# Products of zeros in TensorE's longer waits, and an earlier projection in the second attention

## The chip, the cores and the metric

The kernel runs on 8 cores of one Trainium2 chip. Each core does the whole network on 2 of the 16 sequences of 256 tokens, with no exchange between cores. The metric is the device time of one execution in microseconds, that of the slowest core. Cores 0 to 3 are one die, cores 4 to 7 the other.

## The reference

Eight blocks follow each other on x, each with a residual and a layernorm behind it. Cut to what matters:

```python
x = ln(x + latent_rope_attention(x))      # a0: scores between the 16 heads of one token
x = ln(x + moe_gelu(x))                   # f0: 8 experts of 256, top 2, router is a small MLP
x = ln(x + attention(x))                  # a1: prenorm, latents, 16 heads of 64, softmax over 256
x = ln(x + moe_rms(x))                    # f1: 2 shared + 8 routed experts of 512, sigmoid router
x = ln(x + mamba(x))                      # m2: selective scan, 256 channels x 16 states
x = ln(x + moe_silu(x))                   # f2: 1 shared + 8 routed experts of 512
x = ln(x + window_attention(x))           # a3: each token and its 2 predecessors
x = ln(x + fp4_mlp(x))                    # f3: blockwise FP4 of weights and activations
```

In a1, `h = layernorm(x)`, `c_q = h @ w_down_q.T`, `c_kv = h @ w_down_kv.T`, and queries, keys and values are projected up from these latents. In m2, `h = exp(d_t*A)*h + d_t*x_t*B_t` and `y = h @ C_t` for every token in turn.

## The kernel before

All data of a core stay on chip: 512 tokens as X (token-major, 4 tiles of 128) and, turned, as XH and XL, the high and the low part of x. A product in full precision is three products of halves (`mm3`, lines 60 to 66): weights high by XH, weights low by XH, weights high by XL. Weights come by DMA one stage ahead and are split into high and low by ScalarE or VectorE and GpSimd.

A stage is a set of five programs, one for each engine, written out by hand in the order in which the engine runs them; they wait for each other by semaphores. TensorE enters a stage when SyncE, GpSimd and ScalarE have ended the one before (`pe.wait_ge(made, 3)` in `run`), and then waits for the high and low parts of x (`pe_high`, `pe_low`). A stage ends with `Tail`: statistics on VectorE, a power on GpSimd, the normalisation on VectorE, two transposes on TensorE, the copy to XH on ScalarE and the subtraction to XL on VectorE.

`keep_running(bank, n)` (line 343, its product is line 346) lets TensorE multiply a tile of zeros, `still`, n times, into a bank that nobody reads. It has no wait of its own: what stands behind it on TensorE starts when these n are issued and its own semaphore has come. The kernel before has 394 such products: at the start, in waits of the first attention, and at the ends of stages.

The places that the change touches:
- a0 (`head_attention`): TensorE sums four sets of scores, blends two of them and projects each sequence.
- f0, f1, f2 (`mixture`): hidden products of expert tiles run LAG = 3 tiles ahead of the outward ones; `outward(0)` comes behind `hidden(3)`, and waits for the low part f_hl of the activated tile.
- a1 (`latent_attention`): for each of the two sequences the down-projection (a_wdh, a_wdl) into one bank, then ScalarE copies the latents' high part (a_C, L1469), VectorE subtracts for the low part (L1714), and up-projections, maxima (L1576), turned maxima (L1584), scores and weighing follow in a pipeline of steps c.
- m2 (`selective_scan`): products with x_proj (L1947), dt_proj (L1952), broadcasts of B and C (L1961, L1964), products with the diagonal D (L1972), then 32 steps of scan on VectorE (L2059), product on GpSimd (L1887), sum on TensorE (L1981).
- a3 (`window_attention`): scores of heads (L2183, L2185), sums turned (L2196), inverses turned (L2202), output product (L2209).

## Time and profile before

| | |
|---|---|
| time, median of 3 runs | 470.65 us (470.65 to 471.87) |
| the profiled execution | 471.5 us |
| its span, slowest core | 469.7 us; the eight cores 464.3 to 469.7 |
| PE busy | 421.2 us (90%), 2358 products |
| DVE busy | 384.6 us (82%) |
| ACT, POOL busy | 233.9 us (50%), 202.8 us (43%) |

The second part of its page cuts the span in 40 slices of 11.7 us; a digit is the busy share in tenths, and PEclk the granted clock of TensorE in tenths of 2.4 GHz:

```profile
PE   8998999879999998989999985988878999987993
DVE  5987398777988866389999789999977999869895
PEclk9998899998999999999999996799999999999798
```

The stages follow each other from left to right; a new one starts on TensorE near 51, 91, 201, 269, 355, 418 and 439 us of core 4. In a row of the timeline the first number is the start, the second how long the group took; in brackets stands how long the engine had stood idle and who released it.

### The profile page before, as it was taken

What the parts mean: (1) busy time and instruction counts of PE and PEld (TensorE: products, weight loads), DVE (VectorE), ACT (ScalarE), POOL (GpSimd) and SP (SyncE); (2) the same over time, 40 slices, a digit from 0 to 9 for tenths busy, and PEclk for the clock granted to TensorE, in tenths of its full rate; (3) what the DMA queues carried; (4) which work ended last, traced back from release to release, by engine and by line L of the source; (5) the groups of instructions that cost most, each with busy time, mean ns of one, the idle gap of its engine ahead of it and who ended that gap; (6) DMA issues with size and microseconds to landing.
All of it is one profiled execution on the core that took longest, in us unless ns stands there. A gap on an engine that the chain in (4) does not pass through costs nothing.

```text
span 469.7 us, 6898 instructions; the slowest of 8 cores (464.3 to 469.7 us)
## 1 busy us (share of the span) xinstructions
PE 421.2 (90%) x2358; PEld 319.7 (68%) x2358; DVE 384.6 (82%) x761; ACT 233.9 (50%) x411; POOL 202.8 (43%) x188
## 2 busy tenths in 40 slices
PE   8998999879999998989999985988878999987993
PEld 6876667758889897968888742322246788875773
DVE  5987398777988866389999789999977999869895
ACT  3350685134345433478887276555516777523120
POOL 2875035244444441523664340777742466422101
PEclk9998899998999999999999996799999999999798
DMA  6850300050000000027230060000002230000000
GB/s 160 241 149 2 89 1 1 4 191 1 0 1 1 3 1 17 29 91 179 91 103 0 1 181 0 1 0 0 1 0 91 90 114 5 0 1 1 2 1 22
DMA packets 11131, 21.97 MB, mean 47 GB/s; under 512 B 3060, under 2 KB 5784, under 8 KB 11032
## 3 DMA queue, kind: packets, MB, share of 16 engines
q1 hardware_dynamic: 10440, 18.76, 13.3%
q0 software_dynamic: 512, 2.62, 2.1%
q8 instruction: 19, 0.31, 0.3%
q14 instruction: 16, 0.13, 0.1%
q10 hardware_dynamic: 144, 0.15, 0.1%
HBM read 21.26 MB, written 0.26 MB: 46 GB/s over the span
## 4 chain that ended last, share of the span: by engine, by line
PE 57%; DVE 24%; ACT 8%; issue 5%; DMA 3%; POOL 2%; POOLq 1%; SPq 1%; DVEq 0%; ACTq 0%
DVE m_h L2059 6%; PE bank L1617 6%; PE bank L62 5%; PE bank L66 5%; PE bank L63 5%; ACT bank L1926 4%; PE bank L346 4%; PE bank L1024 4%; PE bank L1025 4%; PE bank L1028 4%; PE bank L607 3%; PE bank L1576 2%; DMA f_rank<-in_f_rank 2%; PE bank L1602 2%; PE bank L1650 2%
## 5 line engine op out<-in xcount | busy, mean ns | idle before, releaser
L1249 DVE TENSOR_TENSOR f_hl<-bank,f_hh 128x512 fp32r<-128x512 f32 x92 | 63.0, 688 | 3.6 <-ACT f_hh L983 1.2
L926 POOL TENSOR_TENSOR f_w_l<-f_w_in,f_w_h 128x1024 fp32r<-128x1024 f32 (+1 forms) x19 | 41.2, 2166 | 47.5 <-ACT f_w_h L949 47.5
L346 PE MATMUL bank<-still 128*128 128x256 bf16 x394 | 53.8, 293 | 1.1 <-POOL still L386 1.1
L1887 POOL TENSOR_TENSOR m_hc<-m_h,m_cs 128x512 f32<-128x512 f32 x31 | 39.4, 1271 | 23.8 <-DVE m_h L2059 23.8
L1240 DVE CAST f_hh<-bank 128x512 fp32r<-128x512 f32 x66 | 45.4, 689 | 3.6 <-ACT bank L972 2.0
L346 PEld LDWEIGHTS bank<-still 128*128 128x128 bf16 x394 | 40.8, 105 | 11.0 <-issue 2.5
L1981 PE MATMUL bank<-m_hc,idF 128*128 128x512 f32 x64 | 37.0, 670 | 9.9 <-POOL m_hc L1887 9.9
L1454 POOL TENSOR_TENSOR a_up_in<-a_up_in 128x256 f32<-128x256 f32 x32 | 24.0, 762 | 48.5 <-DVE a_up_in L1723 48.3
L936 POOL TENSOR_TENSOR f_acc<-f_acc,f_tmp 128x512 f32<-128x512 f32 x20 | 25.9, 1294 | 41.5 <-DVE f_tmp L1211 41.5
L62 PE MATMUL bank<-f_hh,f_w_h 128*128 128x512 f32 x92 | 38.0, 413 | 4.7 <-DVE f_hl L1249 4.6
L2059 DVE TENSOR_TENSOR_SCAN m_h<-bank,m_dbu 128x512 f32<-128x512 f32 x32 | 38.7, 1212 | 0.0
L972 ACT ACTIVATE bank<-bank 128x512 f32<-128x512 f32 x52 | 30.1, 584 | 17.2 <-PE bank L1028 17.1
L66 PE MATMUL bank<-f_hl,f_w_h 128*128 128x512 f32 x92 | 36.2, 393 | 0.0
L63 PE MATMUL bank<-f_hh,f_w_l 128*128 128x512 f32 x92 | 36.0, 392 | 0.0
L1926 ACT ACTIVATE bank<-m_delta,m_a 128x510 f32<-128x510 f32 x32 | 22.1, 690 | 25.9 <-DVE m_h L2059 23.6
L972 ACT ACTIVATE bank<-bank,f_b 128x512 f32<-128x512 f32 x40 | 26.2, 660 | 11.4 <-PE bank L1028 10.8
L1476 ACT ACTIVATE a_pt<-bank 128x512 f32<-128x512 f32 x32 | 18.7, 594 | 26.4 <-PE bank L1602 26.4
L1617 PE MATMUL bank<-a_va,a_pt 128*128 128x65 f32 x256 | 30.9, 275 | 0.0
L1981 PEld LDWEIGHTS bank<-m_hc,idF 128*128 128x128 f32 x64 | 10.1, 195 | 29.9 <-POOL m_hc L1887 28.0
L1617 PEld LDWEIGHTS bank<-a_va,a_pt 128*128 128x128 f32 x256 | 29.8, 192 | 0.9
L1734 DVE TENSOR_REDUCE a_negm<-bank 128x2 f32<-128x512 f32 x32 | 22.1, 689 | 6.7 <-PE bank L1576 6.1
L1723 DVE TENSOR_TENSOR a_up_in<-bank,a_cs 128x512 f32<-128x512 f32 x32 | 21.2, 686 | 5.9 <-PE bank L1550 5.8
(377 smaller groups left out, 1096.1 us busy)
## 6 DMA issues: line engine op xcount, KB each, us to landing
f_w_in<-in_f_w SPq DMA_DIRECT2D x19, 512.0 KB, 5.2
a_up_in<-in_a_up SPq DMA_DIRECT2D x5, 512.0 KB, 7.1
f_w_in<-in_f_w SPq DMA_DIRECT2D x8, 256.0 KB, 4.7
f_sel<-in_f_sel POOLq DMA_DIRECT2D x3, 512.0 KB, 9.0
m_sel<-in_m_sel POOLq DMA_DIRECT2D x1, 1024.0 KB, 11.0
a_fw_in<-in_f_w SPq DMA_DIRECT2D x1, 576.0 KB, 5.2
a_cs<-in_a_cs SPq DMA_DIRECT2D x2, 256.0 KB, 7.7
a_wout<-in_a_wout SPq DMA_DIRECT2D x1, 512.0 KB, 12.0
```

What stands on the lines that cost most here:

```text
L62: nc.tensor.matmul(out, wh, xh, start=start, stop=False)
L63: nc.tensor.matmul(out, wl, xh, start=False, stop=False)
L66: return nc.tensor.matmul(out, wh, xl, start=False, stop=stop)
L346: self.nc.tensor.matmul(bank[:, 0:T], self.still[:, 0:P], self.still[:], start=True, stop=True)
L926: pool.tensor_tensor(w_l[:, e % WR, :], w_in[:, e % RAW, :], w_h[:, e % WR, :].bitcast(F32), ALU.subtract).then_inc(w_low, 1)
L972: act.activation(hidden, hidden, act_fn, bias=b1[:, k:k + 1] if biases else 0.0).then_inc(h_act, 1)
L1240: v.tensor_copy(hh[:, k % HR, :], hidden).then_inc(h_high, 1)
L1249: v.tensor_tensor(hl[:, k % HR, :], hidden, hh[:, k % HR, :].bitcast(F32), ALU.subtract).then_inc(h_split, 1)
L1617: m = nc.tensor.matmul(out, pt[:, n % NP, k * T + t * P:k * T + (t + 1) * P], va[:, k, h, :], start=(k == 0), stop=(k == KC - 1))
L1926: act.activation(after_first(dA[q % RA]), after_first(delta[:, k, :]), ACT.Exp, scale=am[:, k, n:n + 1]).then_inc(dA_done, 1)
L1981: nc.tensor.matmul(ps[bY[k]][:], self.idF[:], hc[:, q % RC, :], start=False, stop=(n == NST - 1)).then_inc(sum_done, 1)
L2059: v.tensor_tensor_scan(h[:, q % RH, :], dA[q % RA], dbu[:, q % RD, :], 0.0, ALU.mult, ALU.add).then_inc(h_done, 1)
```

## The change

It changes how often and where `keep_running` is called. Its calls are moved into waits within the stages: one in a0, one or two in each mixture, five calls in a1, in m2 a call of 34 and calls of 24 and 11 instead of 12 and 12, five calls in a3. At the stage ends there are fewer: 6 instead of 9 in a0, 0 instead of 15 in f0, 6 instead of 8 in f1, m2 and f2. In all there are 507 instead of 394. In a1 the down-projection is written out: both high products of a sequence first and then the two low ones, with zeros between them for the second sequence.

```diff
@@ -654,13 +654,14 @@
                     sum_scores(n)
                 blend(0)
                 project(0)
+                self.keep_running(bA[0], 6)
                 blend(2)
                 self.keep_running(bA[0], 14)
                 project(1)
                 tail[0].pe(pe)
                 self.keep_running(bA[0], 20)
                 tail[1].pe(pe)
-                self.keep_running(bA[0], 9)
+                self.keep_running(bA[0], 6)
 
             def vector(dve, ahead):
                 load.vector(dve)
@@ -1103,8 +1104,10 @@
                         if k == NU + 1:
                             pe.wait_ge(gbc_kept, NR)
                         tail[k - NU].pe_residual()
-                    if rms and k == LAG:
-                        self.keep_running(ps[bO[1]], 6)
+                    if k == LAG:
+                        self.keep_running(ps[bO[1]], {"mlp": 9, "sigmoid": 14, "logits": 12}[router])
+                    if rms and k == LAG + 1:
+                        self.keep_running(ps[bO[1]], 5)
                     if k >= LAG:
                         outward(k - LAG)
                     if k == NU - 1:
@@ -1134,7 +1137,8 @@
                         m.then_inc(tail[s].xt_ps, 1)
                     else:
                         tail[s].pe(pe)
-                self.keep_running(ps[bH[0]], 15 if latent else 8)
+                if not latent:
+                    self.keep_running(ps[bH[0]], 6)
 
             def vector(dve, ahead):
                 v = nc.vector
@@ -1529,16 +1533,23 @@
                 for i in range(S):
                     cols = slice(i * T, (i + 1) * T)
                     given.pe_high(pe, [i])
-                    for r in range(2):
-                        w = slice(r * P, (r + 1) * P)
-                        m = mm3(nc, ps[bLAT[i]][:, r * T:(r + 1) * T], wdh[:, w], wdl[:, w], hh[:, cols], hl[:, cols],
-                                low_ready=None if r else lambda: given.pe_low(pe, [i]))
+                    downs = [(slice(r * P, (r + 1) * P), ps[bLAT[i]][:, r * T:(r + 1) * T]) for r in range(2)]
+                    for r, (w, out) in enumerate(downs):
+                        nc.tensor.matmul(out, wdh[:, w], hh[:, cols], start=(r == 0), stop=False)
+                        nc.tensor.matmul(out, wdl[:, w], hh[:, cols], start=False, stop=False)
+                    if i:
+                        self.keep_running(ps[bM], 4)
+                    given.pe_low(pe, [i])
+                    for r, (w, out) in enumerate(downs):
+                        m = nc.tensor.matmul(out, wdh[:, w], hl[:, cols], start=False, stop=(r == 1))
                     m.then_inc(c_ps, 1)
                 pe.wait_ge(given.tail[S - 1].x_done, 1)
                 pe.sem_inc(entered, 1)
 
                 def project(g, r):
                     i, j = divmod(g, NJ)
+                    if g == r == 0:
+                        self.keep_running(ps[bM], 6)
                     if r == 0 and j == 0:
                         pe.wait_ge(cl_done, i + 1)
                     if g >= 1:
@@ -1664,6 +1675,8 @@
                         maximum(x, 0)
                     if 0 <= g < NG:
                         scores(g)
+                    if 0 <= x < 2:
+                        self.keep_running(ps[bST[0]], 5)
                     if 0 <= x < NG:
                         maximum(x, 1)
 
@@ -1679,6 +1692,7 @@
                         if projected_early(c + 1):
                             project(c + 1, n)
                     if batch_at(c) is not None and not weighed_at(c):
+                        self.keep_running(ps[bST[0]], 7)
                         turn_maxima(batch_at(c))
                     for i, k, half in values_at(c):
                         values(i, k, half)
@@ -1942,7 +1956,7 @@
                 pe.sem_inc(entered, 1)
                 ahead(pe)
                 for k in range(NCH):
-                    self.keep_running(ps[bC[1]], 12)
+                    self.keep_running(ps[bC[1]], (24, 11)[k])
                     pe.wait_ge(xt_done, k + 1)
                     m = nc.tensor.matmul(ps[bDBL][:], xp_w[:, k, :], xt[:, k, :], start=(k == 0), stop=(k == NCH - 1))
                 m.then_inc(dbl_ps, 1)
@@ -1968,6 +1982,7 @@
                 broadcast(1)
                 pe.wait_ge(sz_done, NCH)
                 pe.wait_ge(diag_done, NCH)
+                self.keep_running(ps[bY[0]], 34)
                 for k in range(NCH):
                     nc.tensor.matmul(ps[bY[k]][:], diag[:, k, :], xt[:, k, :], start=True, stop=False)
                 for q in range(NQ):
@@ -1994,7 +2009,7 @@
                 self.keep_running(ps[bB[0]], 12)
                 for s in range(S):
                     tail[s].pe(pe)
-                self.keep_running(ps[bB[0]], 8)
+                self.keep_running(ps[bB[0]], 6)
 
             def vector(dve, ahead):
                 v = nc.vector
@@ -2177,6 +2192,7 @@
                     xh, xl = self.XH[:, s * T:(s + 1) * T], self.XL[:, s * T:(s + 1) * T]
                     mm3(nc, bB[s][:, 0:T], wh[:, 2 * D:], wl[:, 2 * D:], xh, xl).then_inc(v_ps[s], 1)
                 pe.sem_inc(entered, 1)
+                self.keep_running(bD[0], 6)
                 for s in range(S):
 
                     pe.wait_ge(prod_done[s], 1)
@@ -2191,18 +2207,22 @@
                 self.keep_running(bD[0], 14)
                 for s in range(S):
 
+                    if s:
+                        self.keep_running(bC[0], 6)
                     pe.wait_ge(den_done[s], 1)
                     for t in range(KC):
                         mm = nc.tensor.matmul(bD[s][:, t * H:(t + 1) * H], den[s][:, t * P:(t + 1) * P], self.idF[:, 0:P:DH],
                                               start=True, stop=True)
                     mm.then_inc(dent_ps[s], 1)
                 for s in range(S):
+                    self.keep_running(bC[0], (5, 2)[s])
                     pe.wait_ge(rec_done[s], 1)
                     for t in range(KC):
                         mm = nc.tensor.matmul(bD[s][:, T + t * P:T + (t + 1) * P],
                                               recw[s][:, t, :, :].rearrange("p h d -> p (h d)"), self.idF[:],
                                               start=True, stop=True)
                     mm.then_inc(rec_ps[s], 1)
+                self.keep_running(bC[0], 6)
                 for s in range(S):
                     pe.wait_ge(on_done[s], 1)
                     for t in range(KC):
```

The end of f0 and the start of a1 on TensorE, before (L346 are the zeros, the others the down-projection of the two sequences, high and low):

```order
L346 MATMUL bank<-still 128x256 x15
L322 UNCONDITIONAL_BRANCH
L62 MATMUL bank<-XH,a_wdh 128x256
L63 MATMUL bank<-XH,a_wdl 128x256
L66 MATMUL bank<-XL,a_wdh 128x256
L62 MATMUL bank<-XH,a_wdh 128x256
L63 MATMUL bank<-XH,a_wdl 128x256
L66 MATMUL bank<-XL,a_wdh 128x256
L62 MATMUL bank<-XH,a_wdh 128x256
L63 MATMUL bank<-XH,a_wdl 128x256
L66 MATMUL bank<-XL,a_wdh 128x256
L62 MATMUL bank<-XH,a_wdh 128x256
```

and with the change (lines 1538, 1539 and 1544 are the same products with a_wdh and a_wdl):

```order
L322 UNCONDITIONAL_BRANCH
L1538 MATMUL bank<-XH,a_wdh 128x256
L1539 MATMUL bank<-XH,a_wdl 128x256
L1538 MATMUL bank<-XH,a_wdh 128x256
L1539 MATMUL bank<-XH,a_wdl 128x256
L1544 MATMUL bank<-XL,a_wdh 128x256 x2
L1538 MATMUL bank<-XH,a_wdh 128x256
L1539 MATMUL bank<-XH,a_wdl 128x256
L1538 MATMUL bank<-XH,a_wdh 128x256
L1539 MATMUL bank<-XH,a_wdl 128x256
L346 MATMUL bank<-still 128x256 x4
L1544 MATMUL bank<-XL,a_wdh 128x256 x2
```

L322 is the seam of the two stages. The 15 zeros ahead of it are gone, the low products (with XL) stand behind both high ones of their sequence, and 4 zeros stand ahead of the second sequence's low ones.

The second step of a1's pipeline on TensorE, before (L1549 and L1550 project up, L1576 are products for the maxima, L1584 turns them, L1564 and L1565 are values):

```order
L1549 MATMUL bank<-a_C,a_UH 128x256
L1550 MATMUL bank<-a_C,a_UL 128x256
L346 MATMUL bank<-still 128x256 x6
L1576 MATMUL bank<-a_KH,a_QH 128x256 x4
L1584 MATMUL bank<-idF,a_negm 128x128 x2
L1564 MATMUL bank<-a_UH,a_C 128x512
```

and with the change (L1587, L1595, L1575 and L1576 are the same products):

```order
L1560 MATMUL bank<-a_C,a_UH 128x256
L1561 MATMUL bank<-a_C,a_UL 128x256
L346 MATMUL bank<-still 128x256 x6
L1587 MATMUL bank<-a_KH,a_QH 128x256 x2
L346 MATMUL bank<-still 128x256 x5
L1587 MATMUL bank<-a_KH,a_QH 128x256 x2
L346 MATMUL bank<-still 128x256 x7
L1595 MATMUL bank<-idF,a_negm 128x128 x2
```

The two waits between the maxima and their turn now have 5 and 7 zeros in them. The row of 6 was there before.

The end of a3 on TensorE, before (L2190 is the bias, L2196 turns the sums a_den, L2202 the inverses, L2209 is the output product):

```order
L2190 MATMUL bank<-a_bo,a_one_row 128x256
L346 MATMUL bank<-still 128x256 x14
L2196 MATMUL bank<-idF,a_den 128x16 x4
L2202 MATMUL bank<-idF,a_recw 128x128 x4
L2209 MATMUL bank<-a_wo,a_on 128x128 x4
L346 MATMUL bank<-still 128x256 x16
```

and with the change:

```order
L2206 MATMUL bank<-a_bo,a_one_row 128x256
L346 MATMUL bank<-still 128x256 x14
L2214 MATMUL bank<-idF,a_den 128x16 x2
L346 MATMUL bank<-still 128x256 x6
L2214 MATMUL bank<-idF,a_den 128x16 x2
L346 MATMUL bank<-still 128x256 x5
L2221 MATMUL bank<-idF,a_recw 128x128 x2
L346 MATMUL bank<-still 128x256 x2
L2221 MATMUL bank<-idF,a_recw 128x128 x2
L346 MATMUL bank<-still 128x256 x6
L2229 MATMUL bank<-a_wo,a_on 128x128 x4
L346 MATMUL bank<-still 128x256 x16
```

Each group of small products is now divided by sequence, with zeros ahead of each part.

## Rows read from the trace of the kernel before

**Rows 1.** Spans and mean granted clock of the cores
```profile
core 4: 469.7 us, clock 0.964
```

**Rows 2.** Windows of core 4: stretch, length, PE, PEld, DVE, ACT, POOL busy, PEclk
```profile
98.00:112.00 14.00, 11.71 (x74) 9.75 (x76) 9.71 (x16) 6.86 (x13) 5.90 (x9) 0.88 0.22 68
...
292.00:340.00 48.00, 40.41 (x82) 12.87 (x82) 48.00 (x57) 26.51 (x42) 34.96 (x28) 0.93 0.00 1
...
432.00:440.00 8.00, 7.15 (x37) 5.82 (x38) 6.46 (x25) 0.00 (x0) 1.39 (x2) 0.57 0.01 2
```

**Rows 3.** The same window of core 3
```profile
98.00:112.00 14.00, 12.04 (x98) 10.16 (x96) 11.46 (x22) 7.37 (x15) 6.70 (x9) 1.00 0.06 14
```

**Rows 4.** Timeline of core 4, TensorE in the second attention: start, length, instruction
```profile
98.20 0.50 PE L1576 MATMUL bank<-a_KH,a_QH 64*128 64x256 f32 x2 [0.78 <-DVE a_negm L1734]
...
104.14 0.44 PE L1584 MATMUL bank<-idF,a_negm 128*128 128x128 f32 x2 [0.98 <-DVE a_negm L1734]
```

**Rows 5.** Timeline of core 4, the last attention
```profile
431.91 1.56 PE L2202 MATMUL bank<-idF,a_recw 128*128 128x128 f32 x8 [0.60 <-DVE a_recw L2241]
...
434.32 2.07 PE L2209 MATMUL bank<-a_wo,a_on 128*128 128x128 f32 x8 [0.85 <-DVE a_on L2249]
435.57 0.50 DVE L357 BATCH_NORM_STATS2 a_stats<-bank 128x6 f32<-128x128 f32 x2 [0.98 <-PE bank L2209]
```

**Rows 6.** Chain of waits, core 4: start, length, what
```profile
89.50 1.64 PE bank L346 x15
...
272.55 7.71 DMA f_rank<-in_f_rank
```

**Rows 7.** Timeline of core 4, zeros at the first mixture's end
```profile
85.29 1.91 PE L346 MATMUL bank<-still 128*128 128x256 bf16 x16
```

**Rows 8.** Timeline of core 4, TensorE in the first attention
```profile
33.94 0.71 PE L632 MATMUL bank<-a_wout,a_ot 128*128 128x128 f32 x4
...
35.47 3.72 PE L614 MATMUL bank<-a_prod,idF 128*128 128x256 f32 x16 [0.82 <-DVE a_prod L709]
...
44.07 1.22 PE L632 MATMUL bank<-a_wout,a_ot 128*128 128x128 f32 x4
```

**Rows 9.** Timeline of core 4, start of the scan's stage
```profile
268.89 0.38 ACT L158 ACTIVATE XH<-bank 128x256 fp32r<-128x256 f32 x1 [0.42 <-PE bank L163]
...
269.48 0.48 PE L62 MATMUL bank<-XH,m_wh 128*128 128x512 f32 x1
...
275.49 1.13 PE L1947 MATMUL bank<-m_xt,m_xp_w 128*128 128x512 f32 x2 [1.63 <-ACT m_xt L1901]
...
284.51 0.62 PE L1964 MATMUL bank<-m_bc,m_sel 64*128 64x512 f32 x1
...
294.50 3.78 PE L1981 MATMUL bank<-m_hc,idF 128*128 128x512 f32 x4 [1.79 <-POOL m_hc L1887]
```

**Rows 10.** Timeline of core 4, outward products of the first and third mixture
```profile
59.26 0.50 PE L62 MATMUL bank<-f_hh,f_w_h 128*128 128x512 f32 x1 [1.25 <-DVE f_hl L1249]
...
360.48 0.50 PE L62 MATMUL bank<-f_hh,f_w_h 128*128 128x512 f32 x1 [1.52 <-DVE f_hl L1249]
```

**Rows 11.** Timeline of core 3, second attention's first product and next stage's
```profile
88.14 0.36 PE L62 MATMUL bank<-XH,a_wdh 128*128 128x256 f32 x1
...
196.66 0.25 PE L62 MATMUL bank<-f_wrh,XH 128*128 128x8 f32 x1
```

**Rows 12.** Timeline of core 4, start of the second attention
```profile
89.54 0.56 ACT L1006 ACTIVATE XH<-bank,a_ln 128x256 fp32r<-128x256 f32 x1 [0.71 <-PE bank L1133]
...
90.89 0.36 PE L62 MATMUL bank<-XH,a_wdh 128*128 128x256 f32 x1
...
92.29 0.28 PE L66 MATMUL bank<-XL,a_wdh 128*128 128x256 f32 x1
92.52 1.75 DVE L1714 TENSOR_TENSOR a_C<-bank,a_C 64x256 fp32r<-64x256 f32 x4 [1.27 <-ACT a_C L1469]
```

**Rows 13.** Timeline of core 4, first product of the second mixture
```profile
200.68 0.25 PE L62 MATMUL bank<-f_wrh,XH 128*128 128x8 f32 x1
```

## The prediction

> **What bounds the kernel now.** I read the page first. In its second part the engines take turns at being full: the busy digits of PE are 9 through most of the mixtures and the second attention, those of DVE are 9 through the scan. The line PEclk dips near four places: the end of the first attention, the start of the second, the start of the scan, and the last attention. The chain of waits gives PE 57% and DVE 24% of the span, so TensorE is the engine to watch, but not in every stage.
>
> Then I took the stages one by one. The slowest core, core 4, has a span of 469.7 us [rows 1]. The granted clock averages 0.88 over 98 to 112 us on core 4, against 1.00 over the same stretch on core 3 [rows 2, 3]. In 432 to 440 us it is 0.57 [rows 2]: nearly all of that stretch runs at 1.2 GHz instead of 2.4. Ahead of both places TensorE stood in short waits close to each other: 0.78 and 0.98 us in the second attention [rows 4], 0.60 and 0.85 us in the last [rows 5]. These are the waits in which the change puts products of zeros.
>
> The scan is another case. The window 292 to 340 us has DVE busy 48.00 of 48 us [rows 2], with 28 steps of GpSimd in it, so a step takes 1.71 us and DVE sets it. Its start hangs on data, not on TensorE: the chain shows 7.71 us of DMA for f_rank on core 4 [rows 6].
>
> **What a product of zeros costs.** Sixteen of them take 1.91 us, with about 0.27 of that the length of one [rows 7]: (1.91 - 0.27) / 15 = 0.11 us each at 2.4 GHz, twice that at 1.2. The change has a net 113 more of them, 12.4 us of TensorE's time. They cost nothing where they end before the signal that TensorE waits for, and all they overrun where they don't.
>
> **The parts that cost or bring nothing on the path.**
> - First attention, 6 more before the second blend: 0.66 us in a wait of 0.82 [rows 8]. At the stage ends 9 become 6 and 8 become 6 (three times). There the products of the next stage start 0.21 us after ScalarE's copy of the high parts ends (268.89 + 0.38 = 269.27, start 269.48) [rows 9]. That is either the handover or the last zero; bounds 0 to -0.22 us each. I take 0, since such a distance is what a handover between engines looks like.
> - Mixtures: the 9 zeros in the first one stand ahead of an expert's outward product that hardly waits, and push it and the next hidden product back by up to 0.99 us. But the outward product behind those waits 1.25 us for DVE's f_hl [rows 10], so the delay is absorbed there; bounds 0 to +0.99, I take 0. In the third 12 x 0.11 = 1.32 us go into a wait of 1.52 us [rows 10]; in the second it is the same wait, with 6 zeros ahead of it so far and 14 from now on.
> - Scan: 12 more before x_proj in a wait of 1.63 us [rows 9]: 1.32, fits. One less before its second half: -0.11 us, but on core 4 the DMA is later. The 34 zeros (3.7 us at 2.4 GHz, 7.5 at 1.2) stand between the first broadcasts, which end at 285.1, and the products with the diagonal; the first sum starts only at 294.50 [rows 9]. DVE sets the pace, so I take 0 for clock and zeros. On cores whose DMA lands early it may be some tenths of a microsecond less; they aren't the slowest.
>
> **Term 1, the clock in the second attention: -1.27 us.** Here two cores are the experiment. From the first product with a_wdh to the first of the next stage's routing, core 3 takes 196.66 - 88.14 = 108.52 us, core 4 200.68 - 90.89 = 109.79 [rows 11, 12, 13]. Their work is the same, and core 3 had its clock at 1.00 where core 4 had not. With 5, 5 and 7 zeros in these waits (0.55, 0.55, 0.77 us; the waits are 0.78 to 0.98 [rows 4], and the middle one repeats the first) I expect core 4 to look like core 3. Bounds: 0, if the clock falls all the same, and -1.7: 0.12 of 14 us is 1.7 us of clock lost, all of it on the path.
>
> Beside this stands a rule of the Trainium skill ("TensorE: Matmul & The Clock Gate", "Part 1: The HAM clock gate"): what is watched runs free of the program, so that one kernel meets its slow products at other places from execution to execution. The trace agrees in kind, cores 3 and 4 differ. By that rule the slowest core of a timed execution may be one that had nothing to lose here, and the sum would be 0.8 instead of 2.1 us.
>
> **Term 2, the second attention projects its first sequence at once: -0.3 us.** The 15 zeros at the end of the first mixture stand in the chain with 1.64 us [rows 6]. They don't all come back: TensorE may enter only when ScalarE has drained, and its last copy ends at 89.54 + 0.56 = 90.10 [rows 12]; with the 0.21 us of [rows 9] that is 90.3 instead of 90.89. The twelve products are 0.127 us apart ((92.29 - 90.89) / 11). The first six are done 0.59 earlier, so DVE's first two subtractions start at 91.93 instead of 92.52. The second sequence has four products, 4 zeros (0.44) and its two low ones: the last starts at 90.3 + 11 x 0.127 + 0.44 = 92.14, 0.15 earlier than 92.29. Then ScalarE copies (0.65) and DVE's last two subtractions run from 93.1 to 94.0, where before all four (1.75) ended at 94.27. So -0.3 us; bounds 0 (an entry that waits for more) and -0.59 (the whole shift). The 6 zeros ahead of the first up-projection end at 92.9, about when its input is ready.
>
> **Term 3, the clock in the last attention: -0.5 us.** The output product of the first sequence starts at 434.32 and DVE stands 0.98 us before its statistics [rows 5]. Four such products of 128x128 take 0.71 us at 2.4 GHz and 1.22 us at 1.2 (both in the first attention) [rows 8]: -0.51. The inverses ahead of them (1.56 us for two sequences) lie beside DVE's sums over the heads, so their clock is free. The zeros: 6, 6, 5 + 2 and 6, at most 0.66 us each, into waits of 0.60 and 0.85; the 5 (0.55) just fit. Bounds: 0 to -1.0 (half of what the output products of both sequences take, 2.07).
>
> **Sum.** 1.27 + 0.3 + 0.51 = 2.1 us. The profiled execution took 471.5 us for its span of 469.7; less 2.1 is 469.4. It lies 0.85 above the median of 470.65, and from that I get 468.55, say 468.5 (-0.45%). A measurement of this kernel tells about 0.3%, 1.4 us, from no change.
>
> **The rivals.**
> - B, the gain of term 1 is missing in the slowest core: its time is then set by one that kept its clock, as core 3 does. For it: three mechanisms (clock, DMA, start) make a core slow, and only one is cured. Against: core 4 is the slowest and has the fall. Terms 2 and 3 remain: 470.65 - 0.8 = 469.8.
> - C, more: the scan's start on the DMA-bound cores, and the low clock at the end of the first attention, vary too; the latter isn't touched by the change on core 4 (20 zeros stand there in both), but if another core becomes the slowest, it is. About 1.4 more: 467.1.
> - D, slower: the 34 zeros fall into a stretch at 1.2 GHz and hold up the broadcasts of the scan. They then end at 285.1 + 7.5 = 292.6, and the two diagonal products, at the 3.78 us that two sums of the same shape take at 1.2 GHz [rows 9], at 296.4: the first sum is 1.9 us late, where the buffers allow about one step, 1.7. After that TensorE needs 3.78 us for two sums and some 0.9 for two broadcasts (0.62 for one with its end [rows 9]), where two steps of DVE take 3.42: 1.2 us lost for each pair as long as the clock is low. Over three pairs that is 0.2 + 3.6 = 3.8 us, less the 2.1 of the forecast +1.7: 472.3. From two pairs on it outweighs the gain. Against: TensorE would be busy without a break for 10 us, and in none of the mixtures, where it is, is the clock low.
> - E, the zeros don't hold the clock, only term 2 stays: 470.3. Against: at the end of the first mixture zeros fill the same kind of waits, and PEclk is 9 there.
>
> **How the numbers follow.** Forecast 0.60, its own range 467.6 to 469.2. B 0.20, C 0.08, D 0.05, E 0.07. Faster by over 0.3%: forecast and C, 0.68. Within: B and E, 0.27. Slower: D, 0.05. The range leaves out D and about the outer half of C: 466.9 to 470.4.
>
> **What would show it.** Clock 1.00 from 98 to 112 us on every core, and about 108.2 us from a_wdh to the next routing on all of them; the first such product 0.2 us behind ScalarE's copy; over 0.9 in the last attention, DVE's wait for the output product near 0.5 us; the end of the first attention and the mixtures as before. A fall of the clock after the first projections, or a scan with DVE idle, would make it wrong.

## The result, and the profile after

The changed kernel takes 469.47 us, median of 22 runs, against 470.68 in 22 runs of the kernel before: ratio 0.9971, 95% interval [0.9962, 0.9981]. One execution of each 22 was in a slower state of the chip (478.95 and 479.73 us), and the ratio leaves these two out. By the ratio the change is 1.4 us faster (0.29% of 470.68 is 1.36), by the two medians 1.2, where 2.1 were predicted. The profiled execution took 468.65 us, its slowest core 466.8 (before 471.5 and 469.7).

The second part of the page of the changed kernel, three of its lines:

```profile
PE   8998999899999998999999989988879999999893
DVE  4978498769988856389999689999977999969895
PEclk9999999999999999999999997799999999999999
```

Of the four dips of PEclk before, one is left in these digits: the start of the scan. (They round: a fall of the clock at 44.9 us on this core is too short to show in them; it is told below.) The windows of core 1, the slowest one, show the same (stretch, length, busy time of PE, PEld, DVE, ACT and POOL, clock, share of DMA, GB/s):

```profile
98.00:112.00 14.00, 13.56 (x106) 10.99 (x104) 10.87 (x19) 8.07 (x16) 6.67 (x9) 1.00 0.14 42
280.00:292.00 12.00, 10.51 (x44) 6.43 (x44) 11.80 (x21) 7.67 (x12) 1.38 (x2) 0.72 0.00 0
292.00:340.00 48.00, 41.62 (x82) 13.30 (x82) 47.80 (x57) 26.51 (x42) 35.38 (x28) 0.93 0.00 1
...
428.00:436.00 8.00, 6.17 (x50) 4.98 (x49) 7.22 (x26) 0.00 (x0) 1.91 (x3) 1.00 0.00 0
```

The first and the last row answer to [rows 2], where the clock was 0.88 and 0.57. In the scan VectorE is still full and the clock as before. The waits of [rows 4] look like this now, on TensorE of core 1:

```profile
95.85 0.50 PE L1587 MATMUL bank<-a_KH,a_QH 64*128 64x256 f32 x2
96.28 0.72 PE L346 MATMUL bank<-still 128*128 128x256 bf16 x5
97.13 0.50 PE L1587 MATMUL bank<-a_KH,a_QH 64*128 64x256 f32 x2
...
102.02 0.94 PE L346 MATMUL bank<-still 128*128 128x256 bf16 x7
103.07 0.44 PE L1595 MATMUL bank<-idF,a_negm 128*128 128x128 f32 x2
```

There is no bracket in them: nothing that the profile counts as idle is left where 0.78 and 0.98 us were. And the last attention's output products, which answer to [rows 5]:

```profile
431.96 1.16 PE L2229 MATMUL bank<-a_wo,a_on 128*128 128x128 f32 x8 [0.37 <-DVE a_on L2269]
432.71 0.50 DVE L357 BATCH_NORM_STATS2 a_stats<-bank 128x6 f32<-128x128 f32 x2 [0.47 <-PE bank L2229]
```

The eight products take 1.16 us instead of 2.07, and VectorE stands 0.47 us before its statistics instead of 0.98.

**Where the time went, stage by stage.** I took the start of each stage on TensorE from the traces of all eight cores and averaged the lengths. This table is worked out, not a view; the last three columns are experiments that are told below.

| stage (mean of 8 cores, us) | before | changed | second attention only | scan only | 8 at the scan's end |
|---|---|---|---|---|---|
| up to the first mixture | 49.2 | 48.8 | 49.3 | 49.8 | 48.9 |
| first mixture | 39.77 | 39.24 | 39.07 | 39.77 | 39.24 |
| second attention | 109.35 | 108.74 | 108.76 | 109.90 | 108.74 |
| second mixture | 68.80 | 68.74 | 68.73 | 68.80 | 68.73 |
| scan | 84.76 | 85.11 | 85.19 | 84.75 | 84.77 |
| third mixture | 63.26 | 63.17 | 63.15 | 63.27 | 63.15 |
| last attention | 25.1 | 24.5 | 25.1 | 24.9 | 24.5 |

The first row, from 47.5 to 51 us from core to core, is a matter of the clock at the first attention's end and the largest difference between cores. The second attention took 109.8 us on five cores before and 108.5 on three; now it takes 108.7 or 108.8 on all.

The time of an execution is that of its slowest core. So I also use the spans that are recorded for every timed run: the mean over the cores and runs, which is free of that selection, and the slowest core. Before, in the 29 runs of the first group of experiments: mean 467.13, slowest 469.18 on average. Changed: 465.59 and 467.65. Both are 1.5 us less; the two sets of runs need not stand on the same chip, and on one chip the spans of the kernel before averaged 466.4, so this difference is good to some tenths only.

### The profile page after: what moved, and what is told of

The parts are those of the page before. It is cut to its first block, busy times and chain, and to the rows that moved or that the text cites. A ratio compares the mean times of both kernels' runs of the same rounds, so it can differ in the third digit from the quotient of the medians.

```text
span 466.8 us, 7124 instructions; the slowest of 8 cores (464.0 to 466.8 us)
## 1 busy us (share of the span) xinstructions
PE 429.3 (92%) x2471; PEld 325.9 (70%) x2471; DVE 385.0 (82%) x761; ACT 234.1 (50%) x411; POOL 202.8 (43%) x188
## 4 chain that ended last, share of the span: by engine, by line
PE 49%; DVE 25%; ACT 8%; DMA 7%; issue 5%; SPq 2%; POOL 2%; POOLq 1%; another core or an unknown queue 0%; DVEq 0%; ACTq 0%
DVE m_h L2074 7%; PE bank L1628 6%; PE bank L62 5%; PE bank L63 4%; PE bank L66 4%; ACT bank L1940 4%; PE bank L1026 4%; PE bank L1025 4%; PE bank L1029 4%; DMA a_sel_in<-in_a_sel 3%; PE bank L1587 2%; DMA f_rank<-in_f_rank 2%; PE bank L346 2%; PE bank L1661 2%; DVE a_negm L1748 1%
## 5 line engine op out<-in xcount | busy, mean ns | idle before, releaser
L346 PE MATMUL bank<-still 128*128 128x256 bf16 x507 | 67.5, 286 | 2.5 <-DVE X L135 1.4
L346 PEld LDWEIGHTS bank<-still 128*128 128x128 bf16 x507 | 50.4, 103 | 15.2 <-issue 5.6
L1737 DVE TENSOR_TENSOR a_up_in<-bank,a_cs 128x512 f32<-128x512 f32 x32 | 21.1, 685 | 4.9 <-PE bank L1561 4.8
```

The source lines that it names most:

```text
L346: self.nc.tensor.matmul(bank[:, 0:T], self.still[:, 0:P], self.still[:], start=True, stop=True)
```

## The experiments

### Which part brings it

**The second attention's part alone**, in the kernel before:

```
+ projections of sequence 0 ahead of sequence 1; 4 and 6 zeros there
+ 5, 5 and 7 zeros in the waits of the scores
- 15 zeros at the first mixture's end (and 8 -> 6 at the other two)
```

> The kernel before with the second attention's part alone: its first sequence projected at once, 4, 6, 5, 5 and 7 zeros in its waits, and the fewer zeros at the mixtures' ends. Everything else as before. Theory P (each stage gains on every core what the two traces show, and the time follows the mean core rather than the one that was profiled): the second attention takes 108.7 us on all eight cores, with the granted clock at 1.00 in it, the first mixture up to it 39.2 instead of 39.8; the mean over the cores falls by 1.3 x 5/8 + 0.4 = 1.2 us, and the time is 469.5, ratio 0.9975. Theory Q (the slowest core's gain counts in full, and the change's other parts took some of it back): the time falls by 1.7 us, 469.0, ratio 0.9964. Theory R (the seam and not the zeros brings it): the clock still falls on some cores and these take 109.8 there.

Measured: 469.82 us, ratio 0.9969 [0.9955, 0.9983]; the attention takes 108.8 us on all cores without a fall of the clock in it, the first mixture 39.07. The mean core gained 0.96 us. The interval holds both P and Q. R needs a fall of the clock in the attention, and there is none on eight cores: R is out.

**The seam alone**, without any new zeros:

```
+ the projections' new order, and no 15 zeros at the first mixture's end
- the 4, 6, 5, 5, 7 zeros
```

> The kernel before with the seam's part alone: the 15 zeros at the first mixture's end gone (8 become 6 at the ends of the other two), the second attention's first sequence projected ahead of the second, but without the 4 and 6 zeros there and without those in its waits. Theory P (two separate terms): the first mixture up to the second attention takes 39.2 instead of 39.8 us, the attention still 109.8 on five cores or more, with the clock fallen at about 101; together 0.3 to 0.4 us less than before on each core, time 470.6, ratio 0.9992. Theory R (the order and the dropped zeros cure the clock as well): the attention takes 108.7 us and the clock stays at 1.00, ratio 0.9975. If the 15 zeros were what kept the clock up at the entry, it falls there and the stage takes longer than 110.

Measured: 470.32 us, ratio 0.9990 [0.9978, 1.0003]. The first mixture takes 39.07 us, the attention 109.8 to 109.9 on seven cores and 108.5 on one. The window 98 to 112 us of core 4 of this kernel, for comparison with the first row of the windows above:

```profile
98.00:112.00 14.00, 12.09 (x84) 10.03 (x83) 10.15 (x16) 7.23 (x15) 6.69 (x9) 0.88 0.12 29
```

So P holds in that the two terms are separate: the clock needs the zeros. In the traces the seam is worth more than the 0.3 to 0.4 us of P. From the first mixture's start to the second mixture's, a core without a fall took 148.27 us before (39.77 + 108.50) and takes 147.58 here: 0.69. With the zeros (the run before this one) it takes 147.84, and the traces show where the 0.25 goes. First this kernel, core 0, whose attention starts at 87.61:

```profile
88.89 0.40 PE L1539 MATMUL bank<-XL,a_wdh 128*128 128x256 f32 x2
89.25 1.75 DVE L1718 TENSOR_TENSOR a_C<-bank,a_C 64x256 fp32r<-64x256 f32 x4 [0.58 <-ACT a_C L1470]
...
91.68 0.39 PE L1553 MATMUL bank<-a_C,a_UH 128*128 128x256 f32 x1 [0.32 <-DVE a_up_in L1727]
```

Then the one with the second attention's zeros too, core 1, whose attention starts at 87.33:

```profile
88.61 0.61 PE L346 MATMUL bank<-still 128*128 128x256 bf16 x4
88.98 0.48 PE L1541 MATMUL bank<-XL,a_wdh 128*128 128x256 f32 x2
...
90.13 0.86 DVE L1725 TENSOR_TENSOR a_C<-bank,a_C 64x256 fp32r<-64x256 f32 x2 [0.30 <-ACT a_C L1470]
...
91.64 0.39 PE L1557 MATMUL bank<-a_C,a_UH 128*128 128x256 f32 x1 [0.54 <-DVE a_up_in L1734]
```

The second sequence's low products come 1.28 us after the start in the one and 1.65 in the other, and the up-projection that waits for VectorE 4.07 and 4.31. In between VectorE makes its four subtractions in one go (1.75 us) in the one, and in the other waits 0.30 us for the second sequence's copy on ScalarE, which the 4 zeros between the sequences have pushed back. By these rows they cost 0.24 us. (A kernel without these four was not run.) In the three kernels profiled without them (before, this one and the next) the clock fell there on 20 of 24 cores; in the eleven profiled with them on none of 88.

The timed spans do not show the seam's 0.69 us: on one chip the mean core took 467.02 us before and 467.00 with the seam alone, a difference good to about 0.3 us, and the slowest 469.07 and 468.60. In the profile of the seam alone the clock fell in the attention on seven cores instead of five, 0.3 us on the mean, and the scan's stage took 85.05 us instead of 84.76, another 0.3. Whether the seam brings these with it or one profile of each just differs is open.

**The scan's part alone**, in the kernel before, and **the scan's part undone**, in the changed one:

```
- keep_running(ps[bC[1]], 12)      # twice
+ keep_running(ps[bC[1]], (24, 11)[k])
+ keep_running(ps[bY[0]], 34)      # ahead of the diagonal's products
```

> The kernel before with the scan's part alone: 24 and 11 zeros ahead of x_proj instead of 12 and 12, and 34 ahead of the products with the diagonal. In the two profiles this stage took 84.2 to 84.6 us on four cores and 85.1 on the others before, and 84.9 to 85.6 on all after. Theory Z (the zeros cost it): the stage takes 85.0 to 85.5 us on all cores here too, and the time is 0.2 to 0.4 us longer, 470.9 to 471.1, ratio 1.0005 to 1.0009. Theory L (the load of f_rank came later by chance, or because the cores ran more in step): the cores that get f_rank early still take 84.2 to 84.6 us, ratio 0.9995 to 1.0005.

> The changed kernel with the scan's part undone: 12 and 12 zeros ahead of x_proj, none ahead of the products with the diagonal; all other parts of the change are in. Theory Z (the scan's zeros cost the early cores some tenths): the stage is back at 84.2 to 84.6 us on the cores whose f_rank lands early, the mean core gains 0.3 us on the changed kernel, time 469.1, ratio 0.9967. Theory L (loads, not zeros): the stage takes 84.9 to 85.6 us as in the changed kernel, time 469.4, ratio 0.9972. In both the output product of the last attention still comes early and that stage takes 24.5 us.

Measured: alone 470.39 us, ratio 0.9990 [0.9979, 1.0002], the stage 84.75 us on average (84.76 before). Undone 469.19 us, ratio 0.9966 [0.9955, 0.9978], the stage 85.10 on average (85.11 changed). So the zeros moved ahead of x_proj and the 34 cost nothing and bring nothing that can be told from the scatter between profiles, and the 0.3 us of Z are out. The 0.35 us by which the stage is longer on average in the changed kernel comes without them: the kernel with the second attention's part alone has it too, 85.19. What differs is how many cores get their load early and make the first step of the scan at 21.1 us into the stage instead of 22.0 to 22.4: four in the kernel before, two with the scan's part alone, one and one in the two kernels of the second attention, none in the changed one, three in another told below. The stage has three parts: up to the first step it takes 21.74 us on average before and 22.22 changed, from the first to the last step 52.79 and 52.78, behind it 0.12 us less. So the longer stage is a later first step, not a slower scan. Whether the shorter attention shifts it or chance does, these counts don't settle; but two kernels told below, which are the changed one up to here except for the zeros at the first attention's end (in one of them) and have the same zeros in the scan, took 84.76 and 84.77 us, so profiles of one such kernel can differ by as much.

Why do 34 zeros not hold the clock? TensorE of core 0 of the changed kernel at the start of the scan, where they stand:

```profile
275.54 1.98 PE L1966 MATMUL bank<-m_dbl,m_dt_w 32*128 32x512 f32 x4
278.93 0.79 PE L1975 MATMUL bank<-m_bc,m_sel 64*128 64x512 f32 x1 [1.41 <-DVE m_bc L2033]
...
280.93 6.14 PE L346 MATMUL bank<-still 128*128 128x256 bf16 x34
286.91 1.88 PE L1987 MATMUL bank<-m_xt,m_diag 128*128 128x512 f32 x4
```

The clock had fallen at 278.8, in the wait of 1.41 us ahead of them, so most of the 34 ran at 1.2 GHz: 6.14 us instead of 3.8. I moved them.

**The empty wait filled**:

```
+ keep_running(ps[bC[1]], 12)      # ahead of the wait for bc_low
- keep_running(ps[bY[0]], 34)
+ keep_running(ps[bY[0]], 16)
```

> The changed kernel with the zeros at the scan's start put elsewhere: 12 in TensorE's wait for the low parts of B and C (1.4 to 1.7 us, empty in both kernels), and 16 instead of 34 ahead of the products with the diagonal. Theory V (the 34 zeros come after the clock has fallen, so they run at 1.2 GHz in 6.1 us and don't stop a second fall): with the wait filled the first fall (at 277 to 281 us) is gone on most cores, those 4 broadcasts take 0.4 instead of 0.6 us each, and the scan itself 51.4 us on most; mean core 0.2 us less, ratio 0.9968. Theory L (the loads set this stage): 84.9 to 85.6 us as in the changed kernel whatever the clock does, ratio 0.9971.

Measured: 468.65 us, ratio 0.9952 [0.9939, 0.9964]. The same place on core 6:

```profile
277.37 1.48 PE L346 MATMUL bank<-still 128*128 128x256 bf16 x12
279.14 0.49 PE L1976 MATMUL bank<-m_bc,m_sel 64*128 64x512 f32 x1 [0.29 <-DVE m_bc L2034]
...
280.26 1.92 PE L346 MATMUL bank<-still 128*128 128x256 bf16 x16
282.02 1.88 PE L1988 MATMUL bank<-m_xt,m_diag 128*128 128x512 f32 x4
288.06 0.49 PE L1976 MATMUL bank<-m_bc,m_sel 64*128 64x512 f32 x1 [4.16 <-DVE m_dbu L2065]
```

The early fall is gone on all eight cores, as V said, and a later one came on all, in the long wait for VectorE (4.16 us here, 3.30 to 4.16 on the others) or up to 1.0 us behind it. The stage took 85.01 us on average: L is right about it, and V's shorter scan came only on one core. The time is 0.8 us better than the changed kernel's all the same; with five runs on another chip, and the stage unchanged, I don't ascribe that to the scan's zeros.

### What took a part of it back

In the profiles of the run without the scan's part and of the one told last, I met a fall of the clock that the kernel before did not have: as the third mixture starts. It is where the change makes 8 zeros 6, at the scan's end. I tried 8 and 2 there.

**8 zeros at the scan's end**, the rest as changed:

```
- self.keep_running(ps[bB[0]], 6)
+ self.keep_running(ps[bB[0]], 8)
```

> The changed kernel with one number back: 8 zeros instead of 6 at the end of the scan's stage. So far the clock fell at the start of the third mixture on 8 of 40 cores of the profiles of kernels with 6 there (1.0 to 2.7 us each), on none of 32 with 8. Theory F (the 2 dropped zeros let it fall): no fall on the eight cores, the scan's last step to the next routing 11.4 us instead of 11.2 where the clock kept up in both, the mean core as in the changed kernel within 0.1 us, but the slowest core of an execution about 0.5 us less: time 468.9, ratio 0.9960. Theory G (it is the wait of 0.87 us ahead of the transposes, and the 2 zeros don't matter): one or two cores fall, ratio 0.9971 or above.

Measured: 468.04 us, ratio 0.9961 [0.9948, 0.9973].

**2 zeros there**:

```
- self.keep_running(ps[bB[0]], 6)
+ self.keep_running(ps[bB[0]], 2)
```

> The changed kernel with 2 zeros instead of 6 at the end of the scan's stage. In the profiles so far the clock fell as the third mixture starts on 8 of 40 cores with 6 zeros there, and on none of 40 with 8. Theory F (what is dropped there lets it fall): it falls on four cores or more here, the third mixture takes 64.2 us or more on them, and the mean core is 0.4 us or more above the changed kernel's: time 470.0, ratio 0.998. From the scan's last step to the next routing it stays 11.2 us, as ScalarE's copy ends the wait and not the zeros. Theory G (chance, or another cause in those profiles): none to two cores, third mixture 63.2, ratio 0.996 to 0.997.

Measured: 470.34 us, ratio 0.9989 [0.9976, 1.0003]. With 2 the clock falls on four of eight cores, and the third mixture takes 65.9 us on three of them, 64.2 on the fourth, 63.2 on the rest. TensorE at that place, core 5 of this kernel:

```profile
350.36 0.44 PE L163 MATMUL bank<-idF,X 128*128 128x128 f32 x2 [0.44 <-DVE X L135]
350.63 0.38 PE L346 MATMUL bank<-still 128*128 128x256 bf16 x2
351.31 0.27 PE L62 MATMUL bank<-f_wrh,XH 128*128 128x8 f32 x1 [0.29 <-ACTq L320]
...
352.16 0.35 PE L62 MATMUL bank<-f_wrh,XH 128*128 128x8 f32 x1
```

and its windows from 345 us on:

```profile
345.00:352.00 7.00, 5.39 (x43) 4.42 (x41) 4.41 (x20) 0.77 (x2) 1.41 (x2) 0.99 0.00 0
352.00:356.00 4.00, 4.00 (x14) 3.52 (x14) 2.04 (x11) 1.68 (x3) 0.00 (x0) 0.50 0.71 264
```

The same place on core 6 of the kernel with 8, whose first routing product starts at 352.33 and not 351.31 us:

```profile
353.00:357.00 4.00, 4.00 (x25) 3.23 (x25) 2.71 (x14) 2.45 (x4) 0.00 (x0) 1.00 0.73 264
```

14 products against 25 in four microseconds. This is the dose over all profiles:

| zeros at the scan's end | cores with a fall at the third mixture's start |
|---|---|
| 8 | 0 of 40 |
| 6 | 8 of 40 |
| 2 | 4 of 8 |

The price of a fall is 1.1 or 2.7 us, the gain of 6 instead of 8 is 0.12 us: so much earlier comes the next routing behind the scan's last step (11.36 us with 8, 11.24 or 11.25 with 6 and with 2). These counts, and no fall on 24 cores where the wait ahead was filled and the 6 stayed (the next run and two told below), speak for F and against G. They are pooled over kernels that differ elsewhere too; in kernels that differ in this number alone there are 0, 0 and 4 falls on eight cores each with 8, 6 and 2. The changed kernel's own profile shows none, as would happen once in six times at one in five, so that it has them is inferred from the kernels made from it. The timed spans do not show what they cost with 6: the mean core's difference to before was 1.5 us with 8, 1.5 with 6 and 0.8 with 2, and the interval of the run with 8 holds the changed kernel's 0.9971. That 2 zeros cost time is shown, that 6 do is not.

**The scan's end filled**, so that 6 can stay:

```
- self.keep_running(ps[bB[0]], 12)        + self.keep_running(ps[bB[0]], 20)
- for s in range(S): tail[s].pe(pe)       + tail[0].pe(pe); keep_running(..., 3); tail[1].pe(pe)
```

> The changed kernel with the end of the scan's stage filled: 20 zeros instead of 12 ahead of the first transpose (TensorE stands 0.87 us there) and 3 between the two transposes (0.43 us); the 6 at the end stay. Theory F (fewer zeros at stage ends let the clock fall now and then as the third mixture starts: in the two runs before that had 6 there it fell on 4 of 16 cores and cost 1.0 to 2.7 us, in the profiles of three kernels with 8 on none of 24): the fall is gone on all eight cores, the third mixture takes 63.2 us on each, the mean core gains 0.2 us on the changed kernel and the spread between cores gets smaller; time 469.0, ratio 0.9960. Theory N (those falls have nothing to do with the stage end): they come as often, ratio 0.9970. If the zeros overrun TensorE's waits instead, the scan's stage gets 0.1 to 0.3 us longer on all cores.

Measured: 468.47 us, ratio 0.9941 [0.9925, 0.9956]: no fall there, no later start (11.24 us), and the slowest core on average only 1.07 us above the mean core, where the changed kernel has 2.06. These are few runs, and on another chip.

### The first attention's end

The largest difference between the cores is one that the change hardly touches. Core 1 of the changed kernel has it:

```profile
36.49 3.72 PE L614 MATMUL bank<-a_prod,idF 128*128 128x256 f32 x16 [0.71 <-DVE a_prod L710]
40.05 1.69 PE L346 MATMUL bank<-still 128*128 128x256 bf16 x14
43.13 0.70 PE L121 MATMUL bank<-X,idF 128*128 128x256 f32 x2 [1.38 <-DVE a_rope_t L729]
...
46.16 3.40 PE L346 MATMUL bank<-still 128*128 128x256 bf16 x20
49.39 0.38 PE L163 MATMUL bank<-idF,X 128*128 128x128 f32 x2
```

A wait of 1.38 us behind 14 zeros, the clock falls at 44.9, and now 20 zeros take 3.40 us: no bracket stands at the transpose at 49.39, it waited for the zeros and not for its data. **The zeros put elsewhere**:

```
- keep_running(bA[0], 14)     + keep_running(bA[0], 24)     # ahead of project(1)
- keep_running(bA[0], 20)     + keep_running(bA[0], 12)     # between the two transposes
```

> The changed kernel with the zeros at the first attention's end put elsewhere: 24 instead of 14 ahead of the second sequence's output product (TensorE stands 1.38 us there) and 12 instead of 20 between the two transposes. In every kernel so far the clock falls in 43 to 51 us on half of the cores, which then enter the first mixture at 49 to 51 us instead of 47.5 to 48.5: 20 zeros at 1.2 GHz take 3.4 to 4.3 us and hold up the second transpose by up to 1.9. Theory H (the wait that is left and the zeros at the low clock together make the slow cores): no core enters the first mixture after 49.5, the mean core gains 0.6 us, the slowest core of an execution 1 us or more: time 468.4, ratio 0.9950. Theory K (the fall comes from what the stage does earlier, and fewer zeros between the transposes let it come on more cores): the entries are no earlier than now, 47.5 to 51 us, ratio 0.997.

Measured: 468.32 us, ratio 0.9948 [0.9932, 0.9963]. Core 7:

```profile
39.27 2.78 PE L346 MATMUL bank<-still 128*128 128x256 bf16 x24
42.35 0.70 PE L121 MATMUL bank<-X,idF 128*128 128x256 f32 x2 [0.30 <-DVE a_rope_t L729]
...
44.77 1.47 PE L346 MATMUL bank<-still 128*128 128x256 bf16 x12
47.34 0.44 PE L163 MATMUL bank<-idF,X 128*128 128x128 f32 x2 [1.09 <-DVE X L135]
```

The cores enter the first mixture at 47.4 to 48.9 us, 48.15 on average (48.8 in the changed kernel). In all profiles with 14 and 20 the clock falls between 43 and 51 us on 38 of 88 cores; in the three with 24 and 12 on none of 24. On three of these 24 it fell earlier, at 35 to 40 us (on 22 of the 88 before), and they enter at 49.7 to 50.0. So H is right about this fall, and another stays. This run had three falls at the third mixture's start besides.

### The loads of the scan's stage

[Rows 6] had made f_rank the last thing at the scan's start; the chain of the changed kernel says it again:

```profile
269.45 8.19 DMA f_rank<-in_f_rank
```

**The small loads first**:

```
+ for dst, src in loads: sp.dma_start(...)      # moved ahead
  for e in range(RAW): sp.dma_start(w_in ...)
```

> The changed kernel with one swap in the set-up of all three mixtures: the small loads (wr, rank, biases, gains) are issued by SyncE ahead of the three experts' weights, not behind them. Theory S (the scan's start hangs on f_rank, the last of five loads): VectorE's rounding of f_wr runs before 10 us into the scan's stage on every core and the first step of the scan at 21.1 instead of 22.3 us; the stage takes 84.0 to 84.3 us, and the time falls by 0.8 to 1.0 against the changed kernel, 468.6, ratio 0.9955. Theory W (the experts' first weights then become what is waited for, as long as f_rank was): the stage stays at 85.0 to 85.4, ratio 0.9972. A loss of up to 0.5 us (ratio 0.998) would mean that the rounding of the experts' weights, which is longer than that of f_wr, starts later.

Measured: 470.72 us, ratio 0.9990 [0.9976, 1.0004]: neither S nor W, but a loss against the changed kernel. On the same chip the mean core took 466.35 us, and 465.77 in the changed kernel with the scan's part undone. Its profile has falls of the clock at the third mixture's start on three cores (2.7 us on one), and the stage itself took 84.67 us on average, 0.4 less. So it had to be tried with those falls cured.

### Together

**The three fillings together**, and **the three with the small loads first**:

> The changed kernel with three things together: 24 and 12 zeros at the first attention's end instead of 14 and 20, 12 in the wait for the low parts of B and C and 16 instead of 34 ahead of the diagonal's products, 20 and 3 zeros at the scan's end instead of 12 and none. Each alone brought the mean core 0.3 to 0.4 us below the changed kernel. Theory A (three separate causes, which add up): entries into the first mixture at 47.4 to 48.9 us, no clock fall at the third mixture's start, mean core span 464.6, slowest core 465.6, time 467.5, ratio 0.9930. Theory B (the slowest core is then set by the scan's stage, 83.8 to 85.6 us from core to core by its loads, and the three share one gain): 468.1, ratio 0.9942.

> The kernel with the three fillings, and the small loads ahead of the experts' weights in all three set-ups. With the swap alone the first step of the scan came at 21.1 to 21.6 us on four cores and at 22.0 to 22.8 on the others, and the stage took 84.7 us on the mean instead of 85.1; but that run had clock falls at the start of the third mixture on three cores, and its time was 1 us worse than the changed kernel's. Theory S (these falls took the swap's gain, and with the scan's end filled they don't come): the mean core 0.4 us below the kernel with the three fillings, ratio 0.9922. Theory W (the swap itself does harm, since the weights land later): clock falls or late weights at the third mixture again, ratio 0.995 or above.

Measured: the three fillings 467.08 us, ratio 0.9943 [0.9925, 0.9961]; with the small loads first 468.40, ratio 0.9962 [0.9948, 0.9976]. In one group of runs, on one chip, the mean core was 466.41 before, 464.36 with the fillings and 464.77 with the swap as well; the slowest 468.42, 465.40 and 466.63. The three fillings give 3.0 us at the slowest core against before there, about twice the 1.5 of the change. The ratio is B's 0.9942, but with six runs its interval holds A's 0.9930 too, so the time doesn't tell A from B. The swap does harm of its own, as W said: 1.2 us at the slowest core. One thing that it changes is seen on VectorE of core 1 of the kernel with it:

```profile
273.73 0.69 DVE L831 CAST f_w_h<-f_w_in 128x1024 fp32r<-128x1024 f32 x1 [1.08 <-DMA f_w_in<-in_f_w]
275.76 1.65 DVE L831 CAST f_w_h<-f_w_in 128x1024 fp32r<-128x1024 f32 x1 [1.33 <-DMA f_w_in<-in_f_w]
277.33 0.16 DVE L833 CAST f_wrh<-f_wr_in 128x8 fp32r<-128x8 f32 x1
```

The wait for f_rank has become one for the experts' weights, 1.08 and 1.33 us; the first step of the scan comes at 22.4 to 22.7 us on four cores and at 21.1 to 21.4 on the other four, where it was 22.0 to 22.4 on six and 21.1 on two. So the late cores got later by 0.3 us. That doesn't account for the loss: the stage took 84.63 us on average with the swap and 84.71 without, at most 85.29 and 85.52. The largest difference between the two profiles is up to the first mixture, 48.90 and 48.44 us, with two early falls of the clock against one. Where the swap costs its 1.2 us is not shown.

## Why the prediction was right and where it was not

The time (468.5 predicted, 469.47 measured) lies in the range, but 0.27 us above the forecast's own 467.6 to 469.2 and nearer to rival B's 469.8; the gain is two thirds of what was predicted. B rests on a slowest core that had kept its clock in the second attention, and in the profiles without the zeros only 4 of 24 cores did; what fell short stands in the steps below. Step by step:

- **Term 1, the clock in the second attention, -1.27.** Right in mechanism and size: clock 1.00 on all cores. Over the first mixture and the attention a core that had the fall took 149.6 to 149.7 us before and takes 147.98 now, a core that hadn't went from 148.27 to the same: 1.3 to 1.4 us between them. (The attention alone takes 108.7, not 108.2, since it starts earlier, and what is lost of that start is lost in it.) What the sum missed is who pays: it took the gain of a core that had the fall for that of the execution. In the two later profiles of kernels without these zeros 15 of 16 cores had it, so the three of eight in the kernel before were the exception, and rival B had little behind it. Over 20 of 24 cores 1.3 us are 1.1 on the mean core.
- **Term 2, the seam, -0.3.** Measured in the traces: -0.69 alone, -0.43 with the second attention's zeros, -0.3 in the changed kernel with the next item. That the last is the predicted figure is luck: the seam brings 0.13 more than the term says, and the 9 zeros of the next item, put at nothing, take 0.17 back. The start came 0.70 us earlier and not 0.59: TensorE starts 0.08 us behind ScalarE's copy (88.93 + 0.57 = 89.50, then 89.58 below), where I had put 0.21. And the working kept only 0.3 of the shift because of the 4 zeros; without them nearly all of it stays.

```profile
88.93 0.57 ACT L1007 ACTIVATE XH<-bank,a_ln 128x256 fp32r<-128x256 f32 x1 [0.71 <-PE bank L1136]
...
89.58 0.39 PE L1538 MATMUL bank<-XH,a_wdh 128*128 128x256 f32 x1 [0.69 <-ACTq L320]
...
91.22 0.86 DVE L1728 TENSOR_TENSOR a_C<-bank,a_C 64x256 fp32r<-64x256 f32 x2 [0.59 <-ACT a_C L1473]
```

  The steps behind the start are as in [rows 12]: VectorE's first subtraction 1.64 us behind the first product, 1.63 before.
- **The 9 zeros in the first mixture, 0.** They are what the changed kernel has beyond the second attention's part there, and the stage takes 39.24 us with them and 39.07 without: 0.17 us, near the lower end of the bounds. The wait of 1.25 us behind them in [rows 10] shrank to 0.51 (below) and took most of it, not all.

```profile
55.60 1.16 PE L346 MATMUL bank<-still 128*128 128x256 bf16 x9
...
58.65 0.51 PE L62 MATMUL bank<-f_hh,f_w_h 128*128 128x512 f32 x1 [0.51 <-DVE f_hl L1253]
```

- **Term 3, the last attention, -0.5.** Measured 25.1 to 24.5, VectorE's wait 0.98 to 0.47. Right in mechanism and size. No run has this part alone, but the four profiles without it have the fall there on all 32 cores (24.9 to 25.1 us on average), the ten with it on none of 80 (24.5).
- **The stage ends, 0.** This step failed. I took the 0.21 us behind ScalarE's copy in [rows 9] for the handover, and priced fewer zeros by their own length only. Part of it was the last zero: with 6 TensorE starts 0.14 us behind the copy at that place, and at the scan's end 0.09 instead of 0.21, so 0.12 us earlier. And the two zeros that went had kept the clock up there: over the profiles with 6 it falls on one core in five for 1.1 or 2.7 us, an estimate of 0.26 us on the mean core (seven falls of 1.1 and one of 2.7 over 40 cores), which the timed spans neither show nor exclude. The other two ends gave 0.1 and less (68.80 to 68.74, 63.26 to 63.17).
- **The scan's zeros, 0.** Right: with and without them the stage has the same length, within 0.01 us in both pairs of profiles. Rival D did not come: the zeros do run at 1.2 GHz, as it feared (6.14 us), but VectorE stands on its own chain there.
- **From the one core to the time.** The gains of the mean core are about 1.4 (terms 1 and 2: 1.66 where the fall was, 20 of 24 cores, 0.3 elsewhere), 0.5 (term 3), and 0.1 for the ends of the mixtures, less 0.25 for the new falls; that is 1.8. The mean core span went from 467.1 to 465.6, 1.5 us. The rest, 0.3, is about what the two profiles show as a longer scan's stage (84.76 to 85.11), a first step of the scan that comes 0.48 us later. The term was put at nothing; it isn't the scan's zeros, and whether it is chance in the loads stays open. The sum is no tighter than its parts: the seam's share of it is read from traces, and the timed spans of the seam alone do not show it.

From the Trainium skill's rule ("TensorE: Matmul & The Clock Gate", "Part 1: The HAM clock gate") that what is watched runs free of the program, the prediction drew a second sum, 0.8 us: the slowest core may have nothing to lose. The runs came out between: the falls did move from core to core where waits were left open (at the first attention's end 38 of 88, at the third mixture 8 of 40), but where they were filled in the second attention none came on 88.

## What to carry to other kernels

Zeros belong into the wait itself, as many as fit, and ahead of the place where the clock falls; behind it they run at half speed, and can become what the next product waits for. Before some are taken away at a stage's end for a gain of a tenth, ask what the slow products of a whole stretch would cost, and count over all cores and several executions, since one profile may show none of a fall that comes on one core in five. Where the slowest of eight cores is timed, a cure for a fault that strikes at random can be worth more than its average, as the spread between the cores falls as well: with the three fillings the mean core gained 2.05 us and the slowest 3.02.

## What was not expected of the hardware

- TensorE started 0.09 us behind the end of ScalarE's copy at the ends of the first and third mixture and of the scan in the changed kernel, and 0.14 at the second mixture's end; the 0.21 us before had a zero in between.
- With two products of zeros fewer, 0.22 us, the clock fell on 8 of 40 cores instead of 0 of 40, and with six fewer (0.66 us) on 4 of 8.
- The products with eight columns at the third mixture's start (0.25 us each) run on while the clock falls under them (0.35 then): TensorE hadn't stood still for more than 0.88 us in a row in the 8 us before.
- The small loads issued ahead of the three loads of the weights don't make the start earlier on all cores: on four of eight the weights then come as late as f_rank had.
